# Four stages on one core: local layers entered from the attention ahead, fed forward by 512 tokens

**Profile.** The page is one execution under the profiler, slowest core; times in us unless marked ns, Lnnn a source line. Parts: engine busy times, 40 slices in busy tenths (PEclk is TensorE's granted clock), DMA queues, the critical chain, the costliest instruction groups (busy, mean ns, idle before and its releaser), DMA issues. The chain is left out here.

```text
span 5424.1 us, 142815 instructions
## 1 busy us (share of the span) xinstructions
PE 4975.2 (92%) x59480; PEld 3004.8 (55%) x59480; DVE 4434.1 (82%) x9255; ACT 3599.4 (66%) x6399; POOL 2883.1 (53%) x3367
## 2 busy tenths in 40 slices
PE   6999997999999999999999999999986999978978
PEld 2333333666666666666666666666644555544445
DVE  7999995988888888888888888889846777667655
ACT  2787884777777777777777777777742666644522
POOL 2021003878777777787778777777732011024634
PEclk6999998999999999999999999999975898888989
DMA  0000002000000000000000000000000000000000
GB/s 23 1 1 1 1 1 70 14 10 10 25 14 10 10 25 13 10 10 25 14 10 10 30 15 10 10 10 13 4 3 24 2 2 2 2 15 1 1 1 16
DMA packets 46743, 63.26 MB, mean 12 GB/s; under 512 B 11260, under 2 KB 33602, under 8 KB 45202
## 3 DMA queue, kind: packets, MB, share of 16 engines
q1 hardware_dynamic: 46098, 54.14, 3.3%
HBM read 25.17 MB, written 4.19 MB: 5 GB/s over the span
## 5 line engine op out<-in xcount | busy, mean ns | idle before, releaser
L986 PE MATMUL psum<-b_w_qk,b_xst 128*128 128x512 f32 x1536 | 811.4, 610 | 7.6 <-DVE b_cross L1267 6.4
L1416 POOL TENSOR_TENSOR x<-x,b_norm 128x512 f32<-128x512 f32 x576 | 593.6, 1045 | 408.9 <-DVE b_norm L1283 408.9
L1062 PE MATMUL psum<-b_w_vo,b_mixed 128*128 128x128 f32 x6144 | 797.1, 278 | 3.2 <-ACT b_mixed L1163 2.9
L1062 PEld LDWEIGHTS psum<-b_w_vo,b_mixed 128*128 128x128 f32 x6144 | 736.9, 192 | 67.3 <-issue 50.6
L631 DVE TENSOR_REDUCE a_top<-psum 128x1 f32<-128x512 f32 x1024 | 637.2, 681 | 74.2 <-PE psum L457 72.6
L569 ACT ACTIVATE a_prob<-psum 128x512 f32<-128x512 f32 x1024 | 556.4, 601 | 139.4 <-PE psum L473 128.1
L1133 ACT ACTIVATE x<-psum 128x512 f32<-128x512 f32 x768 | 465.4, 606 | 157.3 <-DVE b_norm L1275 144.7
L1163 ACT COPY b_mixed<-psum 128x512 f32<-128x512 f32 x768 | 411.0, 587 | 238.5 <-PE psum L1047 238.5
L1275 DVE TENSOR_REDUCE b_norm<-x 128x8 f32<-128x512 f32 x768 | 513.4, 671 | 67.9 <-ACT x L1133 64.4
L1267 DVE TENSOR_TENSOR b_cross<-psum,b_table 128x512 f32<-128x512 f32 x768 | 521.4, 679 | 0.0
L631 DVE TENSOR_REDUCE c_top<-psum 128x1 f32<-128x512 f32 (+3 forms) x768 | 384.1, 550 | 156.8 <-PE psum L457 154.4
(11 more groups left out here) (326 smaller groups left out, 11202.4 us busy)
## 6 DMA issues: line engine op xcount, KB each, us to landing
b_prev<-b_xs_x SPq DMA_DIRECT2D x24, 384.0 KB
b_w_qk<-in_L_ffn_Wqkv SPq DMA_DIRECT2D x6, 1024.0 KB, 7.2
b_shifted_x<-y SPq DMA_DIRECT2D x24, 224.0 KB, 2.5
b_shifted_f<-y SPq DMA_DIRECT2D x24, 224.0 KB, 2.5
b_w_v<-in_L_ffn_Wqkv SPq DMA_DIRECT2D x6, 512.0 KB, 7.4
b_w_o<-in_L_ffn_Wo SPq DMA_DIRECT2D x6, 512.0 KB, 9.7
b_prev<-b_xs_x SPq DMA_DIRECT2D x24, 112.0 KB
x<-in_L_attn_x SPq DMA_DIRECT2D x4, 512.0 KB, 6.9
```

What stands on the lines that cost most here:

```text
L986: e.matmul(banks[n], xst_of(l, b)[:, P * t:P * (t + 1)], w_qk[l % 2][:, BANK * c:BANK * (c + 1)], start=True, stop=True).then_inc(filled[n ...
L1062: made = e.matmul(banks[n][:, 0:D], mixed[:, h, :], w_vo[l % 2][:, h, :], start=h == 0, stop=h == 2 * PAIRS - 1)
L1416: e.tensor_tensor(rh, rh, bcast(norm[i % 2][:, 1, HPC * c:HPC * (c + 1)], 2, LDIM), ALU.mult).then_inc(sem["scaled"], 1)
```

**Timings so far.**

| what | value |
|---|---|
| time, median of 3 runs | 5413.6 us (5408.56 to 5415.95) |
| the profiled execution: time | 5425.42 us |
| the profiled execution: span | 5424.1 us |
| busy in the span: TensorE, VectorE, ScalarE, GpSimd | 92%, 82%, 66%, 53% |
| mean granted TensorE clock | 0.942 |
| TensorE busy, clock, 0 to 800 us (stage a) | 699.35 us, 0.91 |
| TensorE busy, clock, 860 to 880 us | 1.20 us, 0.62 |
| TensorE busy, clock, 880 to 900 us | 11.55 us, 0.50 |
| TensorE busy, clock, 1100 to 2000 us | 872.12 us, 1.00 |
| TensorE busy, clock, 4000 to 4100 us | 59.12 us, 0.54 |

**Reference program.**

```python
x = x + attn16(layernorm(x))          # stage a: 16 heads of 8, rotary, with biases
x = x + local(layernorm(x))           # stage b: 6 layers, below
x = x + attn16_causal(layernorm(x))   # stage c: 16 heads of 8, causal
x = x + moe_block(layernorm(x))       # stage d: attention with 4 heads, then 8 experts
# local(x): for each of 6 layers
x = attn_layer(shift_tokens(x), Wqkv[i], q_scale[i], k_scale[i], Wo[i]) + x   # windows of 32 tokens, 16 heads of 64
x = ffn_layer(shift_tokens(x), ln_g[i], ln_b[i], W1[i], b1[i], W2[i], b2[i]) + x
# ffn_layer: xn = layernorm(x) * g + bln; a, gate = split(xn @ W1 + b1); (a * gelu(gate)) @ W2 + b2   (341 wide)
# shift_tokens: the second half of the features comes from the token before
```

**Patch.** Stage a: ScalarE, not VectorE, copies bank 7 (`finish`; so in stage c, which is the same function). Three of its buffers become views of one region that also holds the first layer's weights and stage b's small parameters; these are loaded as soon as the last batch's queries, keys and values are split. Each batch of the stream is stored to `kept_x` behind its last addition in stage a, and batches 0 and 1 get stage b's norm behind the last unit's maxima.

Stage b: the norm of batch 2 stands ahead of the stream, that of batch 3 in the first tile's period, the tables of tiles 2 to 7 a period ahead of their tile. The feed forward begins 8 periods after the batch's first tile, and shift, norm, bias and fills go by halves of 512 tokens; the last batch's fills take three banks in turn; its weights have two buffers. The times of the pieces are other numbers. The kept stream is loaded back once the last tile has been turned, and batches 0 to 2 are added ahead of the barrier, batch 3 behind it.

```diff
-def mha_stage(chip, name, w_names, biases, rot, causal):
+def mha_stage(chip, name, w_names, biases, rot, causal, local=None):
...
+        if local:
+            qkv, turn1, xn = local.projected, local.turned, local.normed
+        else:
+            qkv, turn1, xn = sb("qkv", [TILES, 3 * D]), sb("turn1", [TILES, 2 * D]), sb("xn", [TILES, D])
...
+            if local:
+                q = chip.sync
+                q.wait_ge(sem["k_split"], BATCH + 1)
+                q.wait_ge(sem["q_split"], BATCH + 1)
+                q.wait_ge(sem["v_copied"], BATCH)
+                at, turned = slot["turn_x", BATCH - 1, CHUNKS - 1]
+                q.wait_ge(filled[at], turned)
+                local.load()
+                for b in range(BATCH):
+                    at, concluded = slot["conclude", b, CHUNKS - 1]
+                    q.wait_ge(emptied[at], concluded)
+                    local.keep(b)
...
+                if kind == "finish":
+                    c = step[2]
+                    q.wait_ge(sem["valued"], number[end_of_values[i, c]])
+                    if i:
+                        at, turned = slot["turn_back", i - 1, c]
+                        q.wait_ge(filled[at], turned)
+                    e.copy(ot[:, BANK * c:BANK * (c + 1)], banks[7]).then_inc(sem["finished"], 1)
...
                     e.tensor_tensor(low, top[:, :, :], high.bitcast(F32), ALU.subtract).then_inc(sem["shifted"], 1)
-                if kind == "finish":
-                    c = step[2]
-                    q.wait_ge(sem["valued"], number[end_of_values[i, c]])
-                    if i:
-                        at, turned = slot["turn_back", i - 1, c]
-                        q.wait_ge(filled[at], turned)
-                    e.tensor_copy(ot[:, BANK * c:BANK * (c + 1)], banks[7]).then_inc(sem["finished"], 1)
+                    if local and i == 4 * BATCH - 1:
+                        q.wait_ge(sem["rotated"], 2 * BATCH)
+                        at, projected = slot["project", BATCH - 1, TILES - 1]
+                        q.wait_ge(filled[at], projected)
+                        for b in range(EARLY):
+                            at, concluded = slot["conclude", b, CHUNKS - 1]
+                            q.wait_ge(emptied[at], concluded)
+                            local.enter(b)
...
-FF_BEGINS, FF_SLOTS, NORM_PARTS, LAST_PROJECT = 12, 3, 2 * TILES + 4, 3
+FF_BEGINS, FF_SLOTS, NORM_PARTS, LAST_PROJECT = 8, 3, 2 * TPB + 4, 3
...
+    project=(0.29, 2.26, 8.62, 12.22), square=(3.47, 8.24, 10.89, 13.29), rope=(4.23, 10.44, 11.24, 15.80),
...
+EARLY = 2
...
+    put(-9, 0, "enter", 2)
+    put(0, 12.0, "enter", 3)
     for t in range(TILES):
-        put(-9, 0, "table", 0, t)
-    for b in range(BATCH):
-        put(-9 + b, 0, "enter", b)
-    put(-5, 0, "keep")
-    for k in range(2):
-        put(-8 + 2 * k, 1, "move", 0, k, "x")
-        put(-8 + 2 * k, 1.1, "place", 0, k, "x")
-        put(-8 + 2 * k, 1.2, "behind", 0, k)
...
-        put(begin + FF_BEGINS, 0.5, "load_ff", l)
+        put(begin + FF_BEGINS - 12 if l else -9, 0.5, "load_ff", l)
...
+        for h in range(CHUNKS):
+            at = begin + TPB * h
+            put(at - 2, MOVE_F, "move", l, b, "f", h)
+            put(at - 2, PLACE_F, "place", l, b, "f", h)
+            for n in range(NORM_PARTS):
+                put(at - 1, NORM_BEGINS + NORM_STEP * n, "norm", l, b, h, n)
+            for n in range(TPB):
+                put(at, APPLY_BEGINS + APPLY_STEP * n, "apply", l, b, TPB * h + n)
+            put(at, BIAS_BEGINS, "bias", l, b, h)
...
-        fills = [("turn_x", *ahead, c) if k + 2 < DEPTH * BATCH else None for c in range(CHUNKS)]
-        fills += [("turn_f", l, b, c) for c in range(CHUNKS)]
+        fills = []
         for c in range(CHUNKS):
+            if c:
+                fills += [("turn_x", *ahead, part) if k + 2 < DEPTH * BATCH else None for part in range(CHUNKS)]
+            fills += [("turn_f", l, b, c)]
...
+class LocalParts:
...
+        both = chip.sb(scope, "ab", [6 * SEQ])
+        self.projected = both[:, 0:3 * SEQ].rearrange("p (t d) -> p t d", t=TILES)
+        self.turned = both[:, 3 * SEQ:5 * SEQ].rearrange("p (t d) -> p t d", t=TILES)
+        self.normed = both[:, 5 * SEQ:6 * SEQ].rearrange("p (t d) -> p t d", t=TILES)
...
+    def load(self):
+
+        e, ins, small = self.chip.nc.sync, self.chip.ins, self.sem["dma_small"]
+        e.dma_start(self.w_qk, ins["L0_ffn_Wqkv"][0, :, 0:2 * INNER]).then_inc(self.sem["dma_qk0"], 16)
+        e.dma_start(self.w_v, ins["L0_ffn_Wqkv"][0, :, 2 * INNER:]).then_inc(self.sem["dma_vo"], 16)
+        e.dma_start(self.w_o, ins["L0_ffn_Wo"][0].rearrange("(c p) d -> p c d", p=P)).then_inc(self.sem["dma_vo"], 16)
...
+    def keep(self, b):
+
+        batch = slice(TILES * b, TILES * (b + 1))
+        self.chip.nc.sync.dma_start(self.kept[:, batch, :], self.chip.x[:, batch, :]).then_inc(self.sem["dma_kept"], 16)
+
+    def enter(self, b):
+
+        chip, x = self.chip, self.chip.x
+        e, q, chain = chip.nc.vector, chip.vector, chip.chain
+        chip.norm_stats(b % 2, x[:, TILES * b:TILES * (b + 1), :])
+        chip.norm_root(b % 2)
+        q.wait_ge(*chain.now())
+        for t in range(TILES):
+            made = e.tensor_scalar(self.kept_y[:, :, TILES * b + t, :], x[:, TILES * b + t, :].rearrange("p (h d) -> p h d", h=2),
+                                   chip.mean_var[:, b % 2, t, 0:1], chip.spread[:, b % 2, t, 1:2],
+                                   ALU.subtract, ALU.mult)
+            made.then_inc(*((self.sem["entered"], 1) if t == TILES - 1 else chain.step()))
+
+
+def local_stage(chip, local):
...
+    slot, ending = {}, cycle((6, 0, 1))
     for step in order:
         kind = step[0]
-        if kind == "gather":
+        if kind in ("turn_f", "up", "down") and step[1:3] == (DEPTH - 1, BATCH - 1):
+            bank = next(ending)
+            chip.fills[bank] += 1
...
-        rot = part_of_x[0:6] + [sb(f"rot{n}", [BANK])[:, :] for n in range(2)]
-        square = part_of_x[6:8]
+        rot, square = part_of_x, [sb(f"square{n}", [BANK])[:, :] for n in range(2)]
...
-                if kind == "keep":
-                    for b in range(BATCH):
-                        q.wait_ge(*chip.x_ready[b])
-                    e.dma_start(kept, x[:, :, :]).then_inc(sem["dma_kept"], 16)
+            for c in range(4):
+                at, turned = slot["turn", len(stream) - 1, c]
+                q.wait_ge(filled[at], turned)
+            for b in range(BATCH):
+                e.dma_start(x[:, batch(b), :], kept[:, batch(b), :]).then_inc(chip.x_dma[b], 16)
...
-                        q.wait_ge(sem["normed"], TILES * (k + 1))
+                        q.wait_ge(sem["normed"], TPB * (half_of(l, b, c) + 1))
...
+            for b in range(BATCH - 1):
+                at, fed = slot[last_ff(DEPTH - 1, b)]
+                q.wait_ge(emptied[at], fed)
+                give_back(b)
+
+        def give_back(b):
+
+            chip.gpsimd.wait_ge(chip.x_dma[b], 32)
+            rows = x[:, batch(b), :].rearrange("p t (h d) -> p h t d", h=2)
+            nc.gpsimd.tensor_tensor(rows, rows, kept_y[:, :, batch(b), :], ALU.add).then_inc(sem["returned"], 1)
 
         sync_()
...
+        give_back(BATCH - 1)
         for b in range(BATCH):
-            e, q = (nc.vector, chip.vector) if b % 2 == 0 else (nc.gpsimd, chip.gpsimd)
-            nc.sync.dma_start(x[:, batch(b), :], kept[:, batch(b), :]).then_inc(chip.x_dma[b], 16)
-            returned = sem["returned_gpsimd" if b % 2 else "returned_vector"]
-            q.wait_ge(chip.x_dma[b], 32)
-            rows = x[:, batch(b), :].rearrange("p t (h d) -> p h t d", h=2)
-            e.tensor_tensor(rows, rows, kept_y[:, :, batch(b), :], ALU.add).then_inc(returned, 1)
-            chip.x_ready[b] = (returned, b // 2 + 1)
-        for name in ("returned_vector", "returned_gpsimd"):
-            chip.scalar.wait_ge(sem[name], BATCH // 2)
-
-
+            chip.x_ready[b] = sem["returned"], b + 1
+        chip.scalar.wait_ge(sem["returned"], BATCH)
```

More of the change, by code:

```diff
@@ L773, in local_order @@
     put(-9, 0, "load", 0)
+    put(-9, 0, "enter", 2)
+    put(0, 12.0, "enter", 3)
     for t in range(TILES):
-        put(-9, 0, "table", 0, t)
-    for b in range(BATCH):
-        put(-9 + b, 0, "enter", b)
-    put(-5, 0, "keep")
-    for k in range(2):
-        put(-8 + 2 * k, 1, "move", 0, k, "x")
-        put(-8 + 2 * k, 1.1, "place", 0, k, "x")
-        put(-8 + 2 * k, 1.2, "behind", 0, k)
+        put(t - 1 if t > 1 else -7, 0.05, "table", 0, t)
+    for k, (moved, placed, turned) in enumerate((((-8, 1), (-8, 1.1), (-8, 2)), ((-4, 1), (1, PLACE_X), (2, 16.0)))):
+        put(*moved, "move", 0, k, "x")
+        put(*placed, "place", 0, k, "x")
+        put(placed[0], placed[1] + 0.1, "behind", 0, k)
         for c in range(CHUNKS):
-            put(-8 + 2 * k, 2, "turn_x", 0, k, c)
+            put(*turned, "turn_x", 0, k, c)
     for i, (l, b, t) in enumerate(stream):
```

(138 more changed lines are left out.)

104 lines of the change are left out of this document (53 added, 51 removed).

**Effect.** Faster: a run takes 1.7% less time than it did.

The kernel after takes 5322.36 us (median of 4 runs, 5312.64 to 5327.80) against 5411.08 us before (5405.50 to 5415.95): a ratio of 0.9831, 95% interval 0.9811 to 0.9850, or 89 us. The profiled execution took 5312.64 us, 10 us under its kernel's median; that of before took 5425.42 us, 14 us over its own. So the two traces differ by 113 us, of which 24 us are spread between executions.

What follows compares the result with a forecast made beforehand. The prediction took the local stage between its ends as bound by TensorE, with gains only at the seams: start 16, end 19, entry to stage c 8 and stage a 9 sum to 52 us, so 5362 us; range 5325 to 5395 us.

Steps and rivals of the forecast that it cites:

- Start of the local stage, 16 us: Stage b's start: first projection 24 us earlier, less some 8 us for batch 3's norm and tables in the first tiles.
- The 192 tiles keep their pace: Stage b's 192 tiles: TensorE-bound, no matmul taken away, so pace unchanged; moved fills cost about 1 us each, 14 us net.
- the strongest way to the other side: Stage b: new piece times fit worse, half a microsecond lost per tile, 96 us back, 5458 us; chance of slower 0.07.
- End of the local stage, 71 to 38 us: Stage b's end: begun four periods earlier, about 15 fills stay behind the last tile; about 19 us left after charges.
- Entry to stage c, 8 us: Between last fill and stage c: with the stream back already, the norm begins at once, not 9 us later; 8 us.
- Stage a, 9 us: Stage a: VectorE leads; two 0.69 us copies leave it in each of 16 units, 22 us in all, counted as 9 us.
- Stage c I leave as it is: Stage c: no gain or loss counted in the sum.

**Why the prediction was right in direction and too small.**

The forecast was 5362 us, 5325 to 5395 us; measured were 5322.36 us. The main cause of the 89 us is the shorter end of the local stage: from the last tile's last matmul to the last feed forward fill it was 70.5 us and is 25.5 us, 45 us less. Put back to a start 12 periods behind, that end grew to 50.7 us and the kernel to 5365.07 us; put back to one bank it grew to 38.8 us and the kernel to 5333.23 us. Behind it come the copy of bank 7 by ScalarE in stages a and c (19 to 21 us by itself), the start of the local stage (16 us) and the entry to stage c (9 us).

The measured time lies 40 us below the forecast. Three of its steps carry that, each with 10 to 20 us: the 192 tiles were charged 22 us for moved work and grew by 5.8 us (16 us; 11 us by another trace of the old tiles, which were 5 us shorter there); stage c was left at nothing, and about 14 us came from stages c and d; the end of the local stage was put at 38 us and took 25.5 us (12 us). Against them the first projection was put 24 us earlier and came 16.3 us earlier (8 us the other way). The other 5 us are small differences of the remaining steps and of the time before. Had any one of the three come out as forecast, the time would have stayed above 5325 us.

- **Start of the local stage, 16 us: the size came out by luck.** I took 24 us off to the first projection and gave 8 us back in the first tiles. The way from the barrier to the first projection went from 38.7 to 22.4 us, 16.3 us; moving two norms back behind the barrier cost 6.5 us of it. The 8 us for the third norm and the tables are not seen in the tiles, which grew by 5.8 us with these and the moved fills together. So 24 us was too much and 8 us too much as well.
- **The 192 tiles keep their pace: true, but not for the reason given, and the charge on them was too high.** I held that TensorE sets the pace, as it is busy for 97% of the time at full clock, and charged 14 us for fills moved among the tiles and 8 us for norm and tables. The tiles took 3103.7 us and take 3109.5 us, with TensorE busy for 2987 and 2994 us. Part of the charge was a wrong count. I took 35 fills to run alone at the end and 15 to stay, so 20 to move; the timelines of TensorE show 29 (7 of batch 2 and 22 of the last, which has no next batch to turn) and 17, so 12 moved. The pace itself is not TensorE's alone: with the new arrangement and the old times of the pieces the same matmuls took 3174.2 us and the kernel 5382.07 us, with TensorE idle for 166.0 us among them, not 115.9 us. I had named new times that fit the tiles worse as the strongest way to the other side, 96 us back; that danger was real, and the new times avoided it. They do not make the tiles faster than before; they save the 65 us that the new order costs with the old times. The old order with the new times was not run.
- **End of the local stage, 71 to 38 us: sized too small.** The early start gave about what I counted: with one bank the end took 38.8 us (17 fills at 2.3 us each, where I had 15 and a wait). I left out that with three banks VectorE and ScalarE empty one while TensorE fills the next, so that TensorE runs twelve matmuls in a row, and its clock comes back: 0.80 of full speed over the stretch, not 0.59, and 25.5 us. The Trainium skill, in "TensorE: Matmul & The Clock Gate", section "A second HAM failure mode: psum-queue depth-cycling", tells of a bf16 kernel that cycles through PSUM banks, where frequent short idles between groups of matmuls take the clock down and up again. The trace agrees in part: with one bank the gaps were 0.38 to 0.87 us, one of them 1.59 us, and the clock fell to 0.50, but it did not come back before the last fill; and here it was the turn through three banks that brought it back.
- **Entry to stage c, 8 us: right.** The norm starts 0.7 us behind the last fill, not 9.6 us, and the first projection comes 9.0 us sooner.
- **Stage a, 9 us: right.** With the copy alone moved it ended 9.3 us sooner, with the whole change 10.6 us. VectorE led there, and two copies of 0.69 us left it in each unit.
- **"Stage c I leave as it is": wrong.** I put it at nothing without asking about the same copy in the same function. With the copy back on VectorE in stage c alone the kernel took 5343.45 us, 21 us more. The stage took 682 and 694 us in the two traces with the copy on VectorE and 650 to 660 us in the six with it on ScalarE, and TensorE's busy time for the same matmuls was 626 and 638 us against 597 to 607 us: what moved is the granted clock, 0.85 and 0.83 against 0.88 to 0.90. Which of VectorE's delays drops the clock at which place was not isolated.

Stage d's 5.5 us stay open: it took 642.6 and 643.0 us in the two traces with the old end of the local stage, and 637 to 640 us in the six with a new one.

**What to carry to other kernels.**

Work that is left alone behind a pipeline can be worth more than its busy time: here it ran one piece after the other at half the clock, so that starting it earlier (25 us) and giving it a second and third buffer (13 us) both paid. When an order is changed in a pipeline whose engines all take their pieces in one sorted order, the times that sort it have to be looked at again: with the old ones the tiles took 65 us more, more than any seam gave. And a change to a shared function is to be counted in every stage that calls it, also where another engine is the busiest: in stage c TensorE was busy for 626.5 of 682.4 us, and the copy that left VectorE still gave 10 to 21 us.

**What the runs showed of the hardware.**

TensorE stayed at half clock here though none of its gaps was long. With the last batch's fills in one bank, the granted clock was 0.50 from 3990.6 us to the last fill at 4022.3 us. TensorE was busy for 23.3 of these 31.7 us, with no gap over 1.6 us, and its matmuls of 512 columns stayed at 2.07 us a pair; the row of twelve in three banks took 7.42 us, 1.24 us a pair, and the clock went from 0.51 to 1.00 within it.

Two small VectorE instructions lasted fifteen times as long beside a fill of memory by GpSimd. These rows are of the kernel after, the timeline at the entry to stage c:

```profile
4012.08 2.55 POOL L706 MEMSET c_v<- 128x2944 f32 x1
4012.11 2.54 DVE L187 TENSOR_SCALAR mean_var<-mean_var 128x8 f32<-128x8 f32 x1
...
4014.69 2.70 DVE L208 TENSOR_SCALAR spread<-mean_var 128x8 int32<-128x8 int32 x1
4014.76 2.59 POOL L706 MEMSET c_v<- 128x2944 f32 x1
...
4017.50 0.99 POOL L708 MEMSET c_qx<- 128x1024 f32 x1
4017.62 0.17 DVE L214 SCALAR_TENSOR_TENSOR spread<-spread,mean_var 128x8 f32<-128x8 f32 x1
```

The first two VectorE instructions handle 8 elements in each partition and take 0.17 us at the start of stage b. Here each ends within 0.1 us of a memset of GpSimd, and by an estimate from these rows (2.54 and 2.70 us less 0.17 us each) some 5 us of the 15.0 us of this entry are that. The kernel before has the same two at 2.62 and 2.69 us, so they are no part of the 89 us. The third instruction took its usual 0.17 us inside the next memset. The Trainium skill, in "GPSIMD Engine Reference", section "1. Specifications", says that GpSimd's interfaces to SBUF are shared with VectorE, with contention where VectorE uses two ports or reads two inputs from SBUF. The first two rows agree with a shared interface; the third, which reads two inputs, was not slowed. No run here moved the memsets away to show the cause.
